# A graph layer on one core: set-up overlapped with the first block, a merged last step, and the edges' residual add on GpSimd

### Which function is being tuned?

```python
h = jnp.maximum(_layernorm(x, axis=-1), 0.0)
x = x + _L0_gnn_ref(h, edge_index, edge_attr_4, ...)

# inside: messages from both ends of an edge, four aggregates per target, a GRU
m = x @ weight[0]
ea = (edge_attr[:, :3] @ W_e + b_e) * ew
h = jnp.concatenate([m[dst] * ew, m[src] * ew, ea], axis=-1) @ W_pre + b_pre
mean, mean_sq, mn, mx = ...          # per target, over its edges
std = jnp.sqrt(jax.nn.relu(mean_sq - mean * mean) + 1e-05)
out = jnp.concatenate([m, agg, agg * amp, agg * amp * att], axis=-1) @ W_post + b_post
r = jax.nn.sigmoid(i_r + h_r)
z = jax.nn.sigmoid(i_z + h_z)
n = jnp.tanh(i_n + r * h_n)
return (1.0 - z) * n + z * x
```

### Which lines change?

The loads are ordered by first use and split (the first block's rows in two halves, the weights by themselves), and some are started from ScalarE's queue. The memsets move from GpSimd to VectorE, some copies of the set-up to ScalarE, and the scatter indices, bias parts and one weight sum to GpSimd behind its first gathers. Step 0 is written out by hand, with the set-up of the edges in between its chunks. The last step is written out too: it uses free PSUM tiles so that the edge work of blocks 23 and 24 runs side by side, and block 23's scatter no longer waits for the last store. In every step the residual add leaves VectorE for GpSimd, where it stands ahead of the gathers (`finish`).

```diff
+        weights = [(CHP, by_channel), (ROWP[:, ALL_TILES:ROW_COLS], by_row[:, ALL_TILES:ROW_COLS]), ]
+        WEIGHT_LOADS = 16 * (len(weights) + 2)
...
+            for to, of in weights:
+                sp.dma_start(to, of).then_inc(q["weights_loaded"], 16)
+            head = slice(0, GROUPS // 2)
+            tail = slice(GROUPS // 2, GROUPS)
+            sp.dma_start(X[0][:, head, :], rows(x, 0)[:, head, :]).then_inc(q["x_head"], 16)
+            sp.dma_start(X[0][:, tail, :], rows(x, 0)[:, tail, :]).then_inc(x_loaded[0], 16)
...
+            pool.memset(EPSC[:, :], EPS)
+            pool.memset(ONE[:, :], 1.0).then_inc(q["ones_made"], 1)
             pool.memset(ATT[0][:, :], 0.0)
-            pool.memset(ATT[1][:, :], 0.0)
-            pool.memset(WAUG[:, :], 0.0)
-            pool.memset(SBIAS[:, :, :], 0.0)
-            pool.memset(ONESB[:, :], 1.0)
-            pool.memset(DW[:, :, :], 0.0)
-            pool.memset(SW[:, :], 0.0)
-            pool.memset(CARRY[:, :], 0.0)
-            pool.memset(EPSC[:, :], EPS)
-            pool.memset(ONE[:, :], 1.0).then_inc(q["zeroed"], 1)
-            pool.wait_ge(q["setup_loaded"], SETUP_LOADS)
+            pool.memset(ATT[1][:, :], 0.0).then_inc(q["att_zeroed"], 1)
...
+            def finish(b, tiles=TILES):
+
+                t = slice(0, tiles)
+                pool.wait_ge(q["mix_done"], b.times(1, 1))
+                if b.off > 1:
+                    pool.wait_ge(scattered[b.par], b.next(-2).pair(16 * TILES))
+                    pool.wait_ge(q["parked_rows"], b.times(16, -16))
+                pool.tensor_tensor(RES[b.par][:, t, :], DG[:, t, :], XG[b.slot][:, t, 0, :], ALU.add)\
+                    .then_inc(q["res_done"], 1)
...
             def scatter(b, final=False, tiles=TILES):
                 pool.wait_ge(q["res_done"], b.times(1, 1))
-                pool.wait_ge(q["blocks_final"], BLOCKS if final else b.times(1, 2))
+                pool.wait_ge(q["blocks_final"], min(b.off + 2, BLOCKS - 1) if not final else BLOCKS)
...
+                if ends:
+                    finish(i.next(-2))
                 if more:
...
+            post_weights()
+            bias_parts()
+            scatter_rows()
+            block_keys()
...
+            finish(before_last)
+            scatter(before_last)
+            finish(last, LAST_TILES)
             scatter(last, final=True, tiles=LAST_TILES)
...
             def edge_mix_plus(b, tiles=TILES):
                 t = slice(0, tiles)
+                wait(dve, q["res_done"], b.times(1))
                 after("dg")
-                making("dg", tt(DG[:, t, :], DG[:, t, :], NG[:, t, :], ALU.add))
-
-            def edge_residual(b, tiles=TILES):
-                t = slice(0, tiles)
-                if b.j is not None or b.off > 1:
-                    dve.wait_ge(scattered[b.par], b.next(-2).pair(16 * TILES))
-                    dve.wait_ge(q["parked_rows"], b.times(16, -16))
-                after("dg")
-                tt(RES[b.par][:, t, :], DG[:, t, :], XG[b.slot][:, t, 0, :], ALU.add).then_inc(q["res_done"], 1)
+                tt(DG[:, t, :], DG[:, t, :], NG[:, t, :], ALU.add).then_inc(q["mix_done"], 1)
...
+            zeros()
+            no_edges()
+            row_stats(b0, 0)
+            message_root()
+            row_stats(b0, 1)
+            bias_vector()
+            row_stats(b0, 2)
+            row_stats(b0, 3)
+            gate_weights()
+            flags()
+            first_rstd()
+            shifts(b0)
+            run_starts()
+            attr_products()
+            carries()
+            attr_part(0)
+            attr_rest(0)
+            counts()
...
+            scan(b0, 0)
+            rstd(b1)
+            shifts(b1)
+            scan(b0, 1)
+            means(b0)
+            centre_edges(b1)
+            add_x(b0, 2)
+            variances(b0)
+            variances_up(b0)
+            counts_by_tile()
+            amplitudes()
+            weights(b1)
+            weighted(b1)
+            late_rows()
+            dve.wait_ge(q["sidx_made"], 1)
+            step(b1)
...
+            def last_step(i, p):
+
+                reset_n(i, 0)
+                input_n(i, 0)
+                add_x(p, 3)
+                keep_old(i, 0)
+                take_new(i, 0)
+                post_scaled(p)
+                post_sum(p)
+                scan(i, 0, TOUT)
+                means(i)
+                keep_h(i)
+                reset_n(i, 1)
+                input_n(i, 1)
+                variances(i)
+                variances_up(i)
+                edge_reset_n(p, 0)
+                edge_input_n(p, 0)
+                keep_old(i, 1)
+                take_new(i, 1)
+                add_x(i, 0)
+                edge_reset_n(p, 1)
+                edge_input_n(p, 1)
+                post_scaled(i, LAST_TILES, LAST_POST)
+                post_sum(i, LAST_TILES, LAST_POST)
+                add_x(i, 1)
+                edge_mix_less(p)
+                edge_mix_times(p)
+                edge_mix_plus(p)
+                edge_reset_n(i, 0, LAST_GATES)
+                edge_input_n(i, 0, LAST_GATES)
+                edge_mix_less(i, LAST_TILES)
+                edge_mix_times(i, LAST_TILES)
+                edge_mix_plus(i, LAST_TILES)
+
+            last_step(At(None, BLOCKS - 1), At(None, BLOCKS - 2))
...
+            first_roots(False)
+            scale_rows(b0, 0)
+            take_h(b0, 0)
+            scale_rows(b0, 1)
+            gate_r(b0, 0)
+            gate_z(b0, 0)
+            take_h(b0, 1)
+            gate_n(b0, 0)
+            scale_rows(b0, 2)
+            gate_r(b0, 1)
+            gate_z(b0, 1)
...
+            def last_step(i, p):
+
+                pe.wait_ge(q["vt_copied"], i.times(2, halves_of(i)))
+                post(p, None)
+                pe.wait_ge(q["out_done"], i.times(CHUNKS))
+                messages(i, 0, TOUT)
+                rows_in(i, 1)
+                turn_ho(p)
+                gates(i, 1)
+                edge_gates(p, 0)
+                pe.wait_ge(q["scan_done"], i.times(2, 1))
+                rows_out(i, 0)
+                edge_gates(p, 1)
+                rows_out(i, 1)
+                pe.wait_ge(q["sig_r"], i.times(CHUNKS, chunks_of(i)))
+                post(i, None, LAST_TILES, LAST_POST)
+                turn_ho(i, LAST_TILES, LAST_TURNED)
+                edge_gates(i, 0, GATE[:, 2:4, :].rearrange("p a c -> p (a c)"), LAST_GATES, LAST_TILES)
+
+            last_step(At(None, BLOCKS - 1), At(None, BLOCKS - 2))
```

More of the change, by code:

```diff
@@ L314, in _ @@
[L314 to L325, removed]
@@ L335, in _ @@
[L335 to L339, removed]
+            sp.dma_start(seg_rows[0:2, :, :].rearrange("k p c -> p k c"), SEG_A).then_inc(q["seg_saved"], 16)
+            sp.wait_ge(q["wau_split"], 1)
+            for i in range(PARTS):
+                sp.dma_start(wau_rows[:, i, :, :].rearrange("j r c -> r j c"), WAUP[:, :, :]).then_inc(q["wau_saved"], 16)
@@ L464, in step, with link, post_weights, bias_parts @@
                     gather(i.next(2), 1)
+            linked = [0]
+            def link(ins):
+                ins.then_inc(q["pool_chain"], 1)
+                linked[0] += 1
+                pool.wait_ge(q["pool_chain"], linked[0])
+            def post_weights():
+                pool.wait_ge(q["weights_loaded"], WEIGHT_LOADS)
+                for w in (OW1, OW2):
+                    last = pool.tensor_tensor(w[:, 0:C], w[:, 0:C], w[:, 2 * C:3 * C], ALU.add)
+                last.then_inc(q["post_added"], 1)
+            def bias_parts():
+                pool.wait_ge(q["act_prep"], 1)
+                pool.tensor_tensor(BROW[:, 0:2 * C], BIR[:, 0:2 * C], BHR[:, 0:2 * C], ALU.add)
+                pool.tensor_copy(BROW[:, 2 * C:3 * C], BHR[:, 2 * C:3 * C])
+                link(pool.tensor_tensor(BROW[:, 3 * C:4 * C], BIR[:, 2 * C:3 * C], BPOST[:, 2 * C:3 * C], ALU.add))
+                link(pool.tensor_tensor(BROW[:, 0:2 * C], BROW[:, 0:2 * C], BPOST[:, 0:2 * C], ALU.add))
+                for i in range(PARTS):
+                    link(pool.tensor_copy(BPART[:, i, :], BROW[:, :] if i == 0 else BRES[:, :]))
+                    if i < PARTS - 1:
+                        link(pool.tensor_tensor(BRES[:, :], BROW[:, :] if i == 0 else BRES[:, :], BPART[:, i, :], ALU.subtract))
+                pool.sem_inc(q["bias_split"], 1)
+            def scatter_rows():
+                pool.wait_ge(q["keys_loaded"], 16)
+                pool.tensor_copy(KLF[:, :], KL[:, :])
+                link(pool.tensor_copy(W1[:, :], NL[:, :]))
+                link(pool.tensor_tensor(W1[:, :], KLF[:, :], W1[:, :], ALU.subtract))
+                link(pool.tensor_scalar(W1[:, :], W1[:, :], 0.0, float(OUT_OF_RANGE), ALU.is_equal, ALU.mult))
+                link(pool.tensor_tensor(W1[:, :], W1[:, :], KLF[:, :], ALU.add))
+                pool.tensor_copy(SIDX[:, :], W1[:, :]).then_inc(q["sidx_made"], 1)
+            def block_keys():
```

(264 more changed lines are left out.)

382 lines of the change are left out of this document (151 added, 231 removed).

### What does the profiler show before the change?

How to read it: one execution, slowest core, us unless ns; L and a number is a source line. 1 busy time by engine, 2 the same in 40 slices (tenths; PEclk the granted TensorE clock), 3 DMA queues, 4 the chain that set the end, 5 groups by cost and what they waited for, 6 DMA issues and landing times. The chain is left out here.

```text
span 965.6 us, 13488 instructions
## 1 busy us (share of the span) xinstructions
PE 812.4 (84%) x3801; PEld 503.8 (52%) x3801; DVE 862.2 (89%) x1746; ACT 773.8 (80%) x1602; POOL 632.3 (65%) x604
## 2 busy tenths in 40 slices
PE   1177889899999998998999998998999999999871
PEld 0034555555555555655655655655655555555550
DVE  4859799999999999999999999999999999999851
ACT  1178698889889889889889889889888988989930
POOL 5777136777767767776777777776777777762134
PEclk9999899999999999999999999999999999999996
DMA  4343432532542533543444444344354254252211
GB/s 134 76 143 94 157 111 82 185 123 83 188 124 85 188 125 100 174 125 117 158 124 134 142 138 142 121 157 142 103 181 131 88 189 126 86 189 86 98 60 36
DMA packets 45911, 121.74 MB, mean 126 GB/s; under 512 B 14738, under 2 KB 17752, under 8 KB 39694
## 3 DMA queue, kind: packets, MB, share of 16 engines
q1 hardware_dynamic: 27022, 102.82, 30.8%
q0 software_dynamic: 18816, 18.07, 8.2%
HBM read 82.23 MB, written 39.85 MB: 126 GB/s over the span
## 5 line engine op out<-in xcount | busy, mean ns | idle before, releaser
L439 POOL DMA_INDIRECT XG<-in_x,GIDX x392 | 405.1, 1033 | 200.8 <-issue 113.4
L1155 PE MATMUL GATE<-HT,DW 128*128 128x512 f32 x784 | 373.7, 614 | 30.1 <-ACT HT L940 25.7
L444 POOL DMA_INDIRECT out<-RES,FIRST_SIDX x196 | 223.1, 1138 | 114.3 <-issue 59.2
L940 ACT ACTIVATE XN<-X,SHIFT,RSTD 128x64 f32<-128x64 f32 x784 | 270.2, 434 | 0.6
L1155 PEld LDWEIGHTS GATE<-HT,DW 128*128 128x128 f32 x784 | 140.0, 194 | 189.3 <-issue 98.4
L940 ACT ACTIVATE NN<-U,DB 128x512 f32<-128x512 f32 x98 | 70.8, 722 | 80.7 <-DVE U L595 80.7
L1216 PE MATMUL EP<-SW,HOT 128*128 128x256 f32 x392 | 100.6, 379 | 0.0
L545 DVE BATCH_NORM_STATS2 STATS<-X 128x6 f32<-128x128 f32 x392 | 86.0, 286 | 8.9 <-DMA X<-in_x 8.9
L586 DVE SCALAR_TENSOR_TENSOR T<-GATE,DB,SR 128x512 f32<-128x512 f32 x98 | 73.1, 746 | 22.9 <-ACT SR L940 22.9
L1216 PEld LDWEIGHTS EP<-SW,HOT 128*128 128x128 f32 x392 | 74.8, 191 | 13.4
L1164 PEld LDWEIGHTS TOUT<-ID,ZH 128*128 128x128 f32 x392 | 45.1, 141 | 61.9 <-issue 57.1
(11 more groups left out here) (169 smaller groups left out, 1329.5 us busy)
## 6 DMA issues: line engine op xcount, KB each, us to landing
SEG<-seg_rows SPq DMA_DIRECT2D x25, 1536.0 KB, 6.8
X<-in_x SPq DMA_DIRECT2D x24, 1024.0 KB, 7.6
out<-OUT SPq DMA_DIRECT2D x24, 1024.0 KB, 5.1
parked<-RES SPq DMA_DIRECT2D x25, 256.0 KB
XG<-in_x,GIDX POOLq DMA_INDIRECT x392
out<-RES,FIRST_SIDX POOLq DMA_INDIRECT x196
ATT<-attr_rows SPq DMA_DIRECT2D x75, 30.0 KB
attr_rows<-X SPq DMA_DIRECT2D x1, 750.0 KB
```

The lines of the kernel that those rows point to most:

```text
L439: pool.indirect_dma_start(XG[b.slot][:, t, w, :], None, x, bass.IndirectOffsetOnAxis(GIDX[:, at:at + 1], 0)).then_inc(gathered[b.slot], 16)
L444: pool.indirect_dma_start(out, bass.IndirectOffsetOnAxis(index[:, at + t:at + t + 1], 0), results[:, t, :], None, bounds_check=bound, oob_ ...
L940: return act.activation(out_, in_, func, **kw)
L1155: mm(GATE[:, g, :], DW[:, g, :], HT[c % 2][:, :], start=True, stop=True).then_inc(q["gates_done"], 1)
```

### How long did it take before?

| what | value |
|---|---|
| time, median of 3 runs | 967.31 us (965.35 to 968.4) |
| the profiled execution's own time | 967.29 us |
| span of that execution | 965.6 us |
| VectorE busy | 862.2 us, 89% |
| TensorE busy | 812.4 us, 84% |
| ScalarE busy | 773.8 us, 80% |
| GpSimd busy | 632.3 us, 65% |
| granted TensorE clock, mean | 0.984 |

### What did the forecast say?

VectorE's list was taken to bound the step, with TensorE and ScalarE close behind. From 967 us, 11 for the steps, 20 for the set-up and 4 for the tail gave 932 us, 8 times in 10 between 917 and 948.

### What happened to the run time?

The kernel now needs 3.2% less time.

The changed kernel takes 936.73 us (median of 4 runs, 935.58 to 938.11), the kernel before 967.86 us beside it: a ratio of 0.9684 with a 95% interval of 0.966 to 0.9708. The profiled execution has a span of 934.0 us where the one of before had 965.6.

What follows compares the result with a forecast made beforehand.

Steps and rivals of the forecast that it cites:

- the set-up: Before step 1: step 0's chunks fill 26 idle us of VectorE, 4 to 5 us of work leave it; 20 us saved.
- The second term: Steps: taking the 0.685 us add off VectorE gives at most 15 us over 22 steps; counted 0.5 each, 11 us.
- TensorE and ScalarE, close behind: Steps: TensorE busy 91.1% and ScalarE 89.0% beside VectorE's 95.9%, so only 0.5 us a step was counted.
- GpSimd has room for the add: Steps: GpSimd has about 2.2 us of a step free; the add, estimated at 1.0 to 1.6 us, barely fits.
- The feared case: Steps: GpSimd's add takes 4 us beside VectorE, each step grows 1.8 us, 983 us in all; slower overall given 0.05.
- The tail: End of kernel: GpSimd still issues twelve scatters, 1.3 us each, after block 23 is mixed; the end moves 4 us earlier.
- the reason given: Tail: block 23's scatter starts earlier since it no longer awaits the last store; 4 us.

### Why was the prediction right, and where its terms were off?

The main cause of the 31.1 us is the set-up: step 1 starts at 72.89 us instead of 93.39, which is 20.5 us of the 31.6 us of span. The prediction took the set-up for 20 us: step 0 was to fill the 26 us in which VectorE idled in the first 60, 4 to 5 us of work were to leave VectorE, and some waits were to remain. The total held, but its parts came out otherwise: ahead of step 1 VectorE's idle time fell by 12.6 us and its busy time by 7.9. The waits that remain had not been worked out, so it is partly luck that the total came so near. The best evidence is an order undone: with the first block's rows again behind the set-up of the edges, and all else new, the kernel took 946.88 us, and step 1 started 9.9 us later. So about half of the set-up's gain comes from running the first rows while the edges are set up. The other half goes with the earlier loads, the work that left VectorE and the overlap inside step 0, and no run takes these apart.

The second term is the residual add's move from VectorE to GpSimd. The steps were to give 0.5 us each, 11 us in all, out of at most 0.685; they gave 9.4. Two sizes were off. The most that could be won was about 0.60 us a step, not 0.685: VectorE's operations follow each other at 0.60 us though each is recorded with 0.69, and the slot counts. And 0.19 us of it went to a new wait. A few operations behind the add's old place VectorE's scan needs the messages of the next block, which come by way of VectorE's row add, TensorE's transposes and message matmuls, and ScalarE's copy; ScalarE's own list ends at the same moment. The add had filled that time. That TensorE and ScalarE, close behind, would take something back was foreseen; where was not, and my first answer, ScalarE alone, was wrong: with 0.28 us less in ScalarE's list the step stayed at 35.00 us, with VectorE's row add earlier alone at 35.01, with both at 34.79.

That GpSimd has room for the add was right: it takes 1.265 us, within the 1.0 to 1.6 estimated from the memset, and in the middle of the run GpSimd still waits 1.2 us for VectorE's mix ahead of it. With the residual add left out on every engine the step was 35.00 us all the same, so on GpSimd it costs the steps nothing. The Trainium skill (GPSIMD Engine Reference, section "3.1 Elementwise — side-by-side cycle accounting") says of a two-input fp32 add of 2048 elements that it is 1.96 times slower on GpSimd than on VectorE; here, at 512 elements, it is 1265/685 = 1.85 times.

The feared case, 983 us from an add of 4 us beside a VectorE that reads the same memory, did not come. In one step of the trace the add runs from 498.16 to 499.42 us, beside VectorE's row add and its reset of the third gate, and both of these read one operand from PSUM; the row add takes 0.68 us there and the reset 0.75, as they do in the kernel before. The Trainium skill (SBUF — State Buffer, section "Who interferes with whom") says that a VectorE instruction with at most one SBUF input, outside its two-port modes, does not contend with GpSimd; the trace agrees, with those numbers. No step put the add beside an operation with two SBUF inputs. Only once, just ahead of step 2, does the add stand beside a longer operation that works in SBUF alone, and that operation was held until the add had ended (0.56 us instead of 0.32; the last section has the rows); whether it ran in a two-port mode, no row shows. So the fear was right in kind, but the steps hold no such pair.

The tail is the term that was mis-sized: 4 us forecast, 1.6 measured. It was right that GpSimd's scatters at 1.28 us each bound the end, and that the end moves with the start of block 23's scatter. The step that failed is the reason given, that this scatter awaited the last store. The trace of before names the residual add as the releaser, 11.66 us of wait; that add ended at 940.68, 0.56 us ahead of the scatter, and the last store had landed by 940.5. The wait of 22.69 us for a store that stands in that trace at 919.66 us is that of block 22's scatter, and the changed kernel still has such a wait there (6.09 us). What moved block 23's scatter is its own edge work, now mixed 24.3 us after the start of step 24 instead of 27.1. What the prediction left out is that the change puts two of its own adds into GpSimd's row of scatters. GpSimd's timeline at the end of the changed kernel:

```profile
907.06 1.26 POOL L450 TENSOR_TENSOR RES<-DG,XG 128x512 f32<-128x512 f32 x1 [7.42 <-DVE DG L756]
908.60 0.99 POOL L455 DMA_INDIRECT out<-RES,FIRST_SIDX  x1 [0.28 <-POOL RES L450]
...
917.55 0.97 POOL L455 DMA_INDIRECT out<-RES,FIRST_SIDX  x1 [0.30 <-issue]
918.52 0.75 POOL L450 TENSOR_TENSOR RES<-DG,XG 128x256 f32<-128x256 f32 x1
919.56 0.99 POOL L455 DMA_INDIRECT out<-RES,FIRST_SIDX  x1 [0.28 <-POOL RES L450]
```

Between the scatters of block 23 and those of block 24 now stands an add, though block 24 was mixed at 912.2 us and could have been added on VectorE some six us before. With the adds back on VectorE the stage from step 24 to the end took 49.0 us, 3.9 less than the 52.9 of before, and block 23's scatter started 3.9 us earlier in it; that this is near the 4 forecast is luck, since the store was not the cause. On GpSimd the adds give 2.3 of it back. VectorE itself ends 37 us earlier in the changed kernel (912.2 instead of 949.2 us), of which 31.6 show in the span: the rest is hidden behind the scatters.

### What carries over to other kernels?

Where work is moved to an engine with slack, ask where that engine stands last: the same add cost the steps nothing and the tail 2.3 us, where GpSimd's queue sets the end, so the last blocks' adds look better left on VectorE, though no run here moved those two alone. Count what leaves a full engine by the distance between starts, not by the record, and look at what the engine needs next: if its operand comes round through two other engines, the time that the removed operation filled turns into a wait. When shortening one chain ahead of such a wait changes nothing, look for a second that ends at the same time before giving the theory up.

### What did the hardware show besides?

Step 0 written out by hand leaves TensorE a hole: from about 51 to 63 us it waits for VectorE's row add. Windows of the changed kernel (window, length, busy us and instructions of TensorE, its weight loads, VectorE, ScalarE and GpSimd, granted clock, DMA share, GB/s):

```profile
52.00:56.00 4.00, 0.00 (x0) 0.00 (x0) 4.00 (x11) 3.93 (x6) 3.54 (x6) 0.75 0.00 2
56.00:60.00 4.00, 0.00 (x0) 0.00 (x0) 3.96 (x6) 2.72 (x9) 3.42 (x4) 0.50 0.03 8
...
68.00:72.00 4.00, 3.04 (x4) 1.49 (x5) 3.18 (x7) 2.86 (x4) 3.19 (x3) 0.50 0.13 26
...
76.00:80.00 4.00, 2.79 (x13) 1.27 (x11) 1.38 (x2) 3.25 (x7) 2.98 (x4) 1.00 0.77 287
```

In this idle time the granted clock fell to 0.50, the lower of its two levels (1.2 GHz), and it was back at 1.00 in the window from 76 us. TensorE's eight gate matmuls of block 1 then took 6.41 us where the same eight take 3.78 us in a step, 2.6 us more, just ahead of step 1, whose first operations on VectorE wait 1.25 and 0.85 us for them. So a part of what the new set-up wins it loses again by its own hole; no run here fills it.

GpSimd's add can hold an operation of VectorE. Once, just ahead of step 2, VectorE builds the scatter indices (FIRST_SIDX) from W, in SBUF alone. First with all adds on VectorE, then in the changed kernel, then with VectorE's row add earlier and ScalarE's list shortened, with GpSimd's add where it stands beside it:

```profile
118.73 0.32 DVE L1013 TENSOR_SCALAR FIRST_SIDX<-W,LATEF 128x200 int32<-128x200 f32 x1
```

```profile
112.33 1.27 POOL L450 TENSOR_TENSOR RES<-DG,XG 128x512 f32<-128x512 f32 x1 [11.79 <-DVE DG L756]
...
113.16 0.56 DVE L1018 TENSOR_SCALAR FIRST_SIDX<-W,LATEF 128x200 int32<-128x200 f32 x1
```

```profile
114.73 1.27 POOL L450 TENSOR_TENSOR RES<-DG,XG 128x512 f32<-128x512 f32 x1 [16.33 <-DVE DG L756]
...
114.96 1.16 DVE L1018 TENSOR_SCALAR FIRST_SIDX<-W,LATEF 128x200 int32<-128x200 f32 x1
...
120.12 5.40 PE L1364 MATMUL GATE<-HT,DW 128*128 128x512 f32 x8 [2.02 <-ACT HT L1061]
```

The operation takes 0.32 us without the add beside it, in the kernel before too, and 0.56 or 1.16 us with it: both times it ends 0.12 us after the add. In the last trace TensorE then waits 2.02 us for ScalarE (1.07 in the changed kernel), the granted clock is 0.59 from 120 to 124 us, near its lower level (0.50, 1.2 GHz), and the eight gate matmuls take 5.40 us instead of 3.70. With the row add earlier alone the numbers are the same (1.16, 2.02 and 5.40 us). In both runs step 2 takes 1.6 us more than in the changed kernel; that goes with this hold, TensorE's longer wait and the lower clock, and no run shows how much the hold alone costs.
